# Statistics matmuls of the output projection issued two tiles later

**Trace summary.** How to read it: one execution, slowest core, us unless ns; L and a number is a source line. 1 busy time by engine, 2 the same in 40 slices (tenths; PEclk the granted TensorE clock), 3 DMA queues, 4 the chain that set the end, 5 groups by cost and what they waited for, 6 DMA issues and landing times.

```text
span 3656.3 us, 28200 instructions; the slowest of 8 cores (3615.5 to 3656.3 us)
## 1 busy us (share of the span) xinstructions
PE 2751.3 (75%) x8536; PEld 795.8 (22%) x8536; DVE 1192.0 (33%) x1667; ACT 671.8 (18%) x1101; POOL 109.8 (3%) x211
## 2 busy tenths in 40 slices
PE   1887577667767767777666566299999999999992
PEld 0333111111111111111111122033333333333310
DVE  0333034443343443333444110532223333333115
ACT  0110132222223222223222111300000000000022
POOL 0000100000000000000000000000000000000000
PEclk9889855555555555555555699699999999999855
DMA  7221400000000000000000322233333232333102
GB/s 127 47 47 25 61 8 0 0 1 0 0 0 1 0 0 0 1 0 0 0 1 0 104 35 35 35 69 69 70 58 64 53 67 55 61 61 69 35 0 92
DMA packets 34831, 123.53 MB, mean 34 GB/s; under 512 B 4352, under 2 KB 8448, under 8 KB 34048
## 3 DMA queue, kind: packets, MB, share of 16 engines
q0 software_dynamic: 29600, 102.81, 16.4%
q1 hardware_dynamic: 5088, 18.93, 1.5%
HBM read 216.13 MB, written 8.39 MB: 61 GB/s over the span
## 4 chain that ended last, share of the span: by engine, by line
PE 63%; DVE 19%; ACT 7%; issue 6%; DMA 2%; another core or an unknown queue 2%; DVEq 1%; ACTq 0%; POOLq 0%; SPq 0%
PE Ps L380 9%; PE Pg L648 9%; PE Pu L661 9%; PE Pd L700 6%; DVE Row L402 6%; PE Pq L249 5%; PE Po L364 5%; PE Pden L368 5%; PE Po L358 4%; PE Py L532 3%; DVE X L716 3%; ACT ExpT L383 3%; DVE ExpT L390 2%; DVE X L495 1%
## 5 line engine op out<-in xcount | busy, mean ns | idle before, releaser
L383 ACT ACTIVATE ExpT<-Ps 128x512 bf16<-128x512 f32 x768 | 458.5, 597 | 1132.1 <-PE Ps L380 1126.2
L390 DVE TENSOR_TENSOR ExpT<-ExpT,Msk 128x512 bf16<-128x512 bf16 x512 | 217.6, 425 | 905.7 <-ACT ExpT L383 785.6
L380 PE MATMUL Ps<-qT,kT 64*128 64x512 bf16 x768 | 452.2, 606 | 5.6 <-ACT Vst L310 5.6
L700 PE MATMUL Pd<-At,Wd 128*128 128x512 bf16 x1408 | 368.0, 399 | 27.4 <-DVE X L716 25.7
L648 PE MATMUL Pg<-Xb,Wg 128*128 128x512 bf16 x1408 | 319.2, 380 | 2.7 <-DVE CsL L585 2.7
L661 PE MATMUL Pu<-Xb,Wu 128*128 128x512 bf16 x1408 | 319.2, 380 | 0.0
L716 DVE SCALAR_TENSOR_TENSOR X<-Pd,Sd,X 128x512 f32<-128x512 f32 x352 | 264.1, 750 | 158.0 <-PE Pd L700 71.1
L358 PE MATMUL Po<-ExpT,Vst 128*65 128x512 bf16 x384 | 236.9, 617 | 100.4 <-DVE ExpT L390 92.5
L677 DVE SCALAR_TENSOR_TENSOR At<-Pu,Su,Gs 128x512 bf16<-128x512 f32 x88 | 66.0, 750 | 678.1 <-PE Pu L669 678.1
L412 PE MATMUL Pr<-RowB,Ones 1*64 1x512 bf16 x64 | 38.4, 600 | 318.8 <-DVE RowB L405 318.8
L364 PE MATMUL Po<-ExpT,Vst 128*64 128x512 bf16 x384 | 241.7, 630 | 43.8 <-DVE ExpT L390 36.2
(11 more groups left out here) (100 smaller groups left out, 1330.0 us busy)
## 6 DMA issues: line engine op xcount, KB each, us to landing
Wg<-wg POOLq DMA_DIRECT2D x44, 512.0 KB, 6.3
Wu<-wu POOLq DMA_DIRECT2D x44, 512.0 KB, 5.1
Wd<-wd POOLq DMA_DIRECT2D x44, 512.0 KB, 7.1
Xf<-x POOLq DMA_DIRECT2D x1, 8192.0 KB, 59.2
WA<-wq POOLq DMA_DIRECT2D x16, 512.0 KB, 6.4
WA<-wo POOLq DMA_DIRECT2D x16, 512.0 KB, 5.1
X<-x SPq DMA_DIRECT2D x1, 8192.0 KB, 31.3
out<-X SPq DMA_DIRECT2D x16, 512.0 KB, 2.9
```

Source lines behind the costliest of these rows:

```text
L380: ev_smm = p.op("pe", (lambda lk, rq, si: lambda e: e.matmul(Ps[si][:], lk, rq, start=True, stop=True))(lk, rq, si), wait=[ps_last_exp.get ...
L383: ev_e = p.op("act", (lambda si, ei: lambda e: e.activation(ExpT[:, ei * 512:(ei + 1) * 512], Ps[si][:], AF.Exp, bias=np.float32(EXPB), sc ...
L390: ev_e = p.op("dve", (lambda ei, mslot: lambda e: e.tensor_tensor(ExpT[:, ei * 512:(ei + 1) * 512], ExpT[:, ei * 512:(ei + 1) * 512], Msk[ ...
L700: rm = p.op("pe", (lambda pj, gi, s2, j, th, lastg: lambda e: e.matmul(Pd[pj][:], Wd[gi][:, (s2 * ND + j) * 128:(s2 * ND + j + 1) * 128], ...
```

**Old kernel.**

| what | value |
|---|---|
| time, median of 2 runs | 3646.22 us (3626.69 to 3665.74) |
| profiled execution: time / span of its slowest core | 3658.4 us / 3656.3 us |
| PE busy, share of the span | 75% |
| first projection matmul (L532) starts, last one starts | 2044.7 us, 2287.7 us |
| first statistics matmul (L547) starts, last one starts | 2077.5 us, 2289.9 us |
| 2076 to 2291 us: PE busy, DVE busy, ACT busy | 145.82, 22.04, 39.88 us |
| granted clock in that stretch | 0.94 |
| granted clock from 100 to 230 us (query projection) | 0.81 |

**Computes.**

```python
def _layernorm(x, axis=-1, eps=1e-5):
    m = jnp.mean(x, axis=axis, keepdims=True)
    v = jnp.var(x, axis=axis, keepdims=True)
    return (x - m) / jnp.sqrt(v + eps)
...
    out = jnp.einsum('bhqk,bhkd->bhqd', probs, v)
    out = out.transpose(0, 2, 1, 3).reshape(B, S, D_MODEL)
    return out @ Wo
...
    gate = jax.nn.silu(_qlinear(x, wq_gate, s_gate))
    up = _qlinear(x, wq_up, s_up)
    return _qlinear(gate * up, wq_down, s_down)
...
    x = _layernorm(x + _L0_attn_ref(x, L0_attn_Wq, L0_attn_Wk, L0_attn_Wv, L0_attn_Wo), axis=-1)
    x = _layernorm(x + _L0_ffn_ref(x, ...), axis=-1)
```

**Change tried.** The statistics matmuls of a tile are put into a list instead of being issued at once. Ahead of the projection matmuls of a tile, the oldest entry is issued if two are waiting; so the sums of tile n stand ahead of the projection matmuls of tile n + 2. The two entries left are issued after the last tile. Number, operands and order of the sums stay as they were.

```diff
             ev_sq = {}
+            pend_st = []
+
+            def flush_stats():
+                th2, oc2, evb2, evq2 = pend_st.pop(0)
+                p.op("pe", (lambda th, oc: lambda e: e.matmul(
+                    Pst[:, th * 512:(th + 1) * 512], OnesB[:], SCB[th][:],
+                    start=(oc == 0), stop=(oc == 15)))(th2, oc2),
+                    wait=[evb2])
+                ev_sq[(oc2, th2)] = p.op("pe", (lambda th, oc: lambda e: e.matmul(
+                    Pst[:, (2 + th) * 512:(3 + th) * 512], OnesB[:], SQB[th][:],
+                    start=(oc == 0), stop=(oc == 15)))(th2, oc2),
+                    wait=[evq2], sem="PE")
+
             for oc in range(16):
                 for th in range(2):
+                    if len(pend_st) >= 2:
+                        flush_stats()
                     yi = th
...
-                    p.op("pe", (lambda th, oc: lambda e: e.matmul(
-                        Pst[:, th * 512:(th + 1) * 512], OnesB[:], SCB[th][:],
-                        start=(oc == 0), stop=(oc == 15)))(th, oc),
-                        wait=[ev_b])
-                    ev_sq[(oc, th)] = p.op("pe", (lambda th, oc: lambda e: e.matmul(
-                        Pst[:, (2 + th) * 512:(3 + th) * 512], OnesB[:], SQB[th][:],
-                        start=(oc == 0), stop=(oc == 15)))(th, oc),
-                        wait=[ev_q], sem="PE")
+                    pend_st.append((th, oc, ev_b, ev_q))
                 if oc + 2 < 16:
                     dma_wo(oc + 2)
+            while pend_st:
+                flush_stats()
             ev_ln1 = emit_ln("1", ev_sq[(15, 1)], True, Pst, RowL, RowBL)
```

**Effect.** Run time went down by 2.1%.

| | before | after |
|---|---|---|
| time, median (range) | 3630.4 us (3626.32 to 3665.74, 10 runs) | 3565.38 us (3543.05 to 3789.38, 11 runs) |
| profiled execution: time / span of its slowest core | 3658.4 / 3656.3 us | 3548.74 / 3546.8 us |
| first eviction to the first instruction of the layernorm, median of the 8 cores | 215.2 us | 129.4 us |

The ratio of the times is 0.9785, 95% interval 0.9746 to 0.9823: 78 us of 3630.4 us are gone, with an interval of 64 to 92 us. The gain is clear of the noise; whether it is over 2% is not settled, since the interval reaches to 0.9823.

What follows compares the result with a forecast made beforehand. TensorE's matmul pace was to bound the output projection: 30 tiles x 3.9 us = 117 us, about 2 us at the end and 1.5 us slow clock, saving 92 us from 3646 us. Forecast 3554 us, range 3525 to 3588 us.

Steps and rivals of the forecast that it cites:

- TensorE's own pace: Output projection: with the sums' inputs long ready, only TensorE's matmul rate sets a tile, 3.9 us in place of 6.76 us.
- a second tile would be multiplied: Start of the output projection: two tiles are already multiplied when the first eviction ends, about 2076.6 us, so 30 follow.
- 92 us from the output projection: Output projection: the last tile's statistics start near 2197 us in place of 2289.9 us, 92 us less, all on the path.
- 120.5 us: From first eviction's end to last tile's statistics: 117 us for 30 tiles, about 2 us at the end, 1.5 us slow clock.
- The pace of 3.9 us per tile: Output projection, each tile: 18 matmuls, projection and statistics alike, at 0.217 us each.
- 1.5 us for a slow clock: Start of the output projection: some 1.5 us lost to a slow clock, like the earlier tile of 5.01 us.
- The last tile: End of the output projection: about 2 us to the last statistics matmul after the 30 tiles.
- The weight loads: Output projection: about 12 us to land would keep a tile pair at 13.5 us, leaving 3646 us; within 2%: chance 0.14.
- fall to 0.81: Output projection: at the query projection's clock of 0.81 a tile takes 4.8 us and the saving shrinks to about 65 us.
- a median of 3646 us: Whole kernel: the time before the change, which the forecast left standing if there was no gain.
- a gain of over 2%: Whole kernel: faster by over 2%, chance 0.85; within 2% had 0.14 and slower 0.01.

**Why the prediction was right.**

**The cause.** The kernel became faster because TensorE no longer stands still, once per tile of the output projection, until VectorE has added the tile to the residual (the eviction) and ScalarE has made the copy and the square that its two sums read. With the old order kept and the sums fed from other data that were ready, the kernel took 3542.5 us against 3631.34 us before and 3565.38 us with the change, and a tile took 4.09 us, as with the change (4.08 us). The wait, with the clock that it costs, accounts for the gain, and the order is only the means to hide it. The Trainium skill, "TensorE: Matmul & The Clock Gate", section "Part 2: What happens when you issue a matmul", says that matmuls stay in program order and only weight loads are pulled ahead. The trace agrees: in the kernel before, projection matmuls with free buffers stood behind a sum that waited 1.83 us.

**That TensorE's own pace sets a tile once both waits are gone** was the base of the sum, and it held: TensorE was busy for all of the 108 us of the steady part. Either wait alone keeps a tile long. With only the square sums later, the wait for the cast remained and a tile took 5.98 us; with only the copy sums later, the wait for the square remained, a tile took 6.70 us and the time did not move (ratio 0.9993, interval 0.9967 to 1.002). The sum also had it right that a second tile would be multiplied while the first eviction waits for the residual input X: 30 tiles were left behind that wait, where the kernel before had 31.

**The size.** The forecast took 92 us from the output projection; from the end of its first eviction to the last tile's copy sum, core 6 needed 213.3 us before and 128.4 us after, so 84.9 us. The forecast had 120.5 us for what took 128.4 us. Two terms of its sum were too small:
- The pace of 3.9 us per tile was 18 times the spacing of the projection matmuls, 0.217 us. Measured are 4.08 us: 3.56 us from the first projection matmul to the copy sum, 0.21 us to the square sum, 0.31 us to the next projection. Sixteen spacings are 3.47 us and one is 0.22 us, so the change to the sums and the change back cost some 0.09 us each. Over 29 tiles that is 5.2 us.
- The start had 1.5 us for a slow clock. The first tile after X landed waited 2.1 us for the cast and square of the very first tile, whose sums stand ahead of it, and its matmuls took 6.04 us instead of 3.56 us, with a granted clock of 0.50 for the first 4.3 us: 4.6 us, 3.1 us more than said. The last tile was 0.4 us shorter than forecast.

**The clock** had no term in the gain that was forecast. It was the smaller part of the gain: with eight idle-time matmuls per tile added to the kernel before, the granted clock rose from 0.94 to 0.99 and the stretch fell by 9 us, while a tile kept its 6.49 us. By this run about 9 of the 86 us by which the cores' stretch fell are the clock's, which leaves some 77 us for the wait itself. The Trainium skill, "TensorE: Matmul & The Clock Gate", section "A second HAM failure mode: psum-queue depth-cycling", describes small idle gaps between groups of matmuls that make the clock swing. The trace of before agrees: its median matmul is at full speed, 379 ns, and single tiles took 4.95 us for what takes 3.57 us, with a granted clock of 0.50 in their first half.

**The weight loads** were named as the strongest way to no gain, if they took some 12 us to land. They did not matter. They were asked for every 8.16 us instead of every 13.7 us in the mean, the DMA share rose from 0.21 in the stretch to 0.39 in its steady part, and they still landed in 5.1 us. One issued at 2095.12 us had 8.0 us until its buffer was read at 2103.13 us, so some 2.9 us were to spare, and no row has TensorE waiting for a weight. Nor did the clock fall to 0.81, the value of the query projection that the forecast weighed: it was 1.00 in the steady part. That 0.81 stood only on cores 6 and 7 of the one execution it was read from; the other six cores had 1.00 there in the query projection, and so had all eight after (100 to 230 us).

**The total.** The forecast was 3554 us; the median was 3565.38 us, and the ratio of 0.9785 makes 3552 us of the 3630.4 us before. That it came so close is in part luck: two errors went against each other. The forecast started from a median of 3646 us that came from two runs, 16 us above that of ten runs, and it took off 92 us where the stretch fell by 84 to 88 us. It also gave a gain of over 2% a chance of 0.85; the ratio lies there, but its interval (0.9746 to 0.9823) does not settle it.

**What to carry to other kernels.**

Where an engine that keeps program order makes a result and later consumes what other engines make of it, let it do its next piece of work before it consumes. Check that the chain on the other engines (here 2.2 us of eviction, cast and square) fits under that piece (3.6 us), and that there are buffers enough to wait that long. Move every consumer that waits: here moving the early one alone brought nothing, and moving the late one alone brought 24.8 of the 86 us of this stretch. For the forecast, count each change between different kinds of matmuls, and not only their columns.

**What was not expected of the hardware.**

A change between projection matmuls (128 columns of weights) and sums (one column) costs some 0.09 us in each direction beyond the spacing of 0.217 us. It does not take another number of columns: in the feed-forward part of the kernel before, sixteen matmuls and the step to weights of one row by 128 columns also took 3.56 us (2394.72 to 2398.28 us), and the step back 0.30 us. A change of the PSUM bank between two streams with 128 columns of weights costs nothing: in the kernel with the filled wait, sixteen projection matmuls and the step to the added ones took 2125.23 - 2121.77 = 3.46 us, where the step to a sum makes it 3.56 us. The Trainium skill, "TensorEngine Tiling (Array Packing)", section "Key Properties", says that a change of the tiling mode drains TensorE. The two spacings fit that, but no run here shows whether the sums count as another mode. Another candidate is the weight load: at both changes it starts together with its matmul (0.08 us at 2098.53 us in the kernel after), while inside a stream it starts one matmul ahead (at 2098.01 us for the matmul at 2098.22 us). Which of the two is the cost stays open.

The slow tiles did not follow the length of the longest wait. With waits of 1.83 and 0.34 us per tile the kernel before had six slow tiles behind the first one after the load of X, on each of the six cores whose rows are complete; with the square sums alone later, and so the wait of 1.83 us alone, none on cores 1, 2, 3 and 7; with the copy sums alone later, and so a single wait of 2.55 us, three on core 7 and two or three on other cores. What sets them off stays open.
